# Four of seven far key shifts fetched by DMA into row buffers instead of shifted on TensorE

**Trace summary.** One profiled execution on the slowest core, in us unless ns is written; L12 is line 12 of the kernel. 1 busy time (PEld: TensorE's weight loads), 2 busy tenths in 40 slices (PEclk: granted clock), 3 DMA queues, 4 the chain that ended last, 5 costly groups with the idle time before them and its releaser, 6 DMA issues. The chain is left out here.

```text
span 1426.6 us, 22549 instructions
## 1 busy us (share of the span) xinstructions
PE 1052.3 (74%) x7056; PEld 768.2 (54%) x7056; DVE 1127.4 (79%) x1966; ACT 509.6 (36%) x1023; POOL 591.4 (41%) x444
## 2 busy tenths in 40 slices
PE   5546554564405998999578989989889998477776
PEld 4445543443302446777246666767666776365554
DVE  7879996954597777999698787979797989377776
ACT  4366666200044463333112323333423333133332
POOL 0200000008900157774454535261707081877775
PEclk9878887557757999999889999999999999789998
DMA  8245554998234014553247676867676777277665
GB/s 281 67 177 201 214 198 127 291 333 312 83 119 162 16 59 145 178 180 126 103 133 231 185 234 199 241 191 235 206 220 192 238 215 226 90 212 219 213 207 158
DMA packets 244963, 264.66 MB, mean 186 GB/s; under 512 B 22016, under 2 KB 229248, under 8 KB 242816
## 3 DMA queue, kind: packets, MB, share of 16 engines
q1 hardware_dynamic: 195808, 191.27, 43.1%
q10 hardware_dynamic: 36768, 38.54, 8.1%
q0 software_dynamic: 12288, 33.57, 7.4%
HBM read 166.57 MB, written 96.73 MB: 185 GB/s over the span
## 5 line engine op out<-in xcount | busy, mean ns | idle before, releaser
L1727 POOL TENSOR_TENSOR j_acc<-j_acc,j_pr 128x1024 f32<-128x1024 f32 x80 | 191.2, 2391 | 13.2 <-DVEq L1796 1.4
L1607 PEld LDWEIGHTS j_hp<-j_xT,j_wa 128*128 128x128 f32 x1280 | 157.1, 194 | 9.6 <-issue 5.8
L1607 PE MATMUL j_hp<-j_xT,j_wa 128*128 128x128 f32 x1280 | 157.8, 277 | 0.7 <-issue 0.6
L1880 POOL DMA_INDIRECT m_gt<-slots_out,GIDX x128 | 137.4, 1073 | 41.3 <-issue 38.7
L1107 POOL DMA_INDIRECT slots_in<-g_xr,SIDX x108 | 119.1, 1103 | 65.0 <-issue 64.3
L1727 POOL TENSOR_TENSOR j_acc<-j_pr 128x1024 f32<-128x1024 f32 x8 | 18.8, 2350 | 272.1 <-DVEq L1796 272.1
L1632 PE MATMUL j_slot<-K,SH 128*128 128x512 f32 x224 | 116.1, 636 | 20.6 <-DVE j_prod L1757 11.8
L1765 DVE TENSOR_REDUCE j_sc<-j_prod 128x32 f32<-128x1024 f32 x104 | 127.7, 1228 | 3.6
L1632 PE MATMUL j_slot<-V,SH 128*128 128x512 f32 x224 | 113.7, 627 | 19.1 <-DVE j_pr L1788 14.9
L559 PE MATMUL c_vtp<-ident,c_v 128*128 128x128 f32 x256 | 44.4, 346 | 86.2 <-DVE c_v L486 86.2
L1681 ACT COPY j_ob<-j_op 128x512 f32<-128x512 f32 x80 | 47.0, 587 | 165.5 <-PE j_op L1619 165.5
(11 more groups left out here) (301 smaller groups left out, 2428.0 us busy)
## 6 DMA issues: line engine op xcount, KB each, us to landing
j_wa<-in_L_ffn_W_dram SPq DMA_DIRECT2D x320, 128.0 KB
slots_in<-zero SPq DMA_DIRECT2D x20, 1024.0 KB, 5.9
j_xs<-slots_in SPq DMA_DIRECT2D x80, 256.0 KB, 3.3
j_wb<-in_L_ffn_W_dram SPq DMA_DIRECT2D x160, 128.0 KB, 2.7
slots_out<-j_ob ACTq DMA_DIRECT2D x80, 256.0 KB, 3.1
v_powers<-c_v SPq DMA_DIRECT2D x16, 1024.0 KB, 4.0
e_table<-padded_taps SPq DMA_DIRECT2D x32, 512.0 KB, 7.3
e_table<-v_powers SPq DMA_DIRECT2D x32, 512.0 KB, 6.4
```

The lines of the kernel that those rows point to most:

```text
L1607: last = pe.matmul(hp[b][:, i, own], WA[b][:, t, i, d, :], xT[b][:, d, own], start=(d == 0), stop=(d == KD - 1))
L1727: pool.tensor_tensor(dst, first[:], PR[n % NPR][:], ALU.add).then_inc(folded, 1)
L1880: pool.indirect_dma_start(gt[b][:, n, :], None, o_dram, bass.IndirectOffsetOnAxis(GIDX[:, j, n:n + 1], 0)).then_inc(got[b], 16)
```

**Starting point.**

| what | us |
|---|---|
| median of 3 runs | 1430.76 |
| the profiled execution's own time | 1428.41 |
| its span in the trace | 1426.6 |
| VectorE busy over the span | 1127.4 |
| TensorE busy over the span | 1052.3 |
| GpSimd busy over the span | 591.4 |
| ScalarE busy over the span | 509.6 |
| mean of one GpSimd addition of 128 x 1024 (L1727, 80 of them) | 2.391 |

**Reference program.**

```python
offsets = jnp.concatenate([jnp.zeros((1,), jnp.int32), (2 ** jnp.arange(n_pow)).astype(jnp.int32)])
pos = jnp.arange(s)[:, None] - offsets[None, :]
valid, posc = pos >= 0, jnp.clip(pos, 0)
kg, vg = kh[:, :, posc], vh[:, :, posc]                     # 8 heads of 32, s = 4096 tokens
sc = jnp.einsum('bhsd,bhskd->bhsk', qh, kg) / np.sqrt(d)
w = jax.nn.softmax(jnp.where(valid[None, None], sc, -jnp.inf), axis=-1)
tele = jnp.einsum('bhsk,bhskd->bhsd', w, vg)
```

**Patch.** Of the seven far key shifts of a head, those by 64, 128, 512 and 2048 tokens are no longer made by TensorE: four transfers on ScalarE's queue copy rows of K to lower rows of four buffers of 128 x 1024 each, those of the next head issued right after a head's exponentials. The rows that no copy writes are covered by a clearing of the buffers' first 64 partitions, done once by VectorE at the start. VectorE then does one product of 128 x 1024 instead of two of 128 x 512 for these shifts. The key shifts by 32, 256 and 1024 and all seven value shifts stay on TensorE, with the moves numbered anew (6 and 14 a head).

```diff
+    BY_DMA = [64, 128, 512, 2048]
+    BY_PE = [o for o in OFFSETS if o >= NJ and o not in BY_DMA]
+    NK, NV = 2 * len(BY_PE), 2 * (NO - NEAR)
+    PER_HEAD = NK + NV
...
-    HALVES = 2 * 14 * NH
+    HALVES = PER_HEAD * NH
...
+        KF = [k.sb(f"j_kf{i}", [P, NJ, DH]) for i in range(len(BY_DMA))]
...
             def _(act):
+                def fetch_keys(h):
+                    for i, o in enumerate(BY_DMA):
+                        act.dma_start(KF[i][o // NJ:P, :, :], K[0:P - o // NJ, h, :, :]).then_inc(kf_in[i], 16)
+
                 def exponentials(h):
                     act.wait_ge(shifted, h + 1)
                     act.activation(SC[:], SC[:], ACT.Exp, scale=SCALE).then_inc(exped, 1)
+                    if h + 1 < NH:
+                        fetch_keys(h + 1)
...
                 act.preload_act_table(ACT.Exp)
+                act.wait_ge(blank, 1)
+                fetch_keys(0)
...
+                for kf in KF:
+                    last = ve.memset(kf[0:SHIFTS[0], :, :], 0.0)
+                last.then_inc(blank, 1)
...
-                        if o >= NJ:
+                        if o in BY_DMA:
+                            i = BY_DMA.index(o)
+                            ve.wait_ge(kf_in[i], 16 * h + 16)
+                            link(ve.tensor_tensor(prod[:], q, KF[i][:], ALU.mult))
+                        elif o >= NJ:
                             for hf in range(2):
-                                n = 28 * h + pos + hf
+                                n = half_of(h, 0, o, hf)
                                 ve.wait_ge(moved, n + 1)
                                 ve.tensor_tensor(prod[:, columns(hf), :], q[:, columns(hf), :], slot[n % NSLOT][:],
                                                  ALU.mult).then_inc(taken, 1)
```

More of the change, by code:

```diff
@@ L1491, in due, with shift_of, half_of @@
         return [g for g in range(NGR) if steps[g] == t]
-    def half_step(n):
-        u = n // 2
-        return STEPS * (u // 14) + NO * (u // 7 % 2) + 2 * (u % 7)
-    HALVES = 2 * 14 * NH
+    def shift_of(n):
+        h, m = n // PER_HEAD, n % PER_HEAD
+        if m < NK:
+            return h, 0, BY_PE[m // 2], m % 2
+        return h, 1, NJ << ((m - NK) // 2), m % 2
+    def half_step(n):
+        h, which, o, hf = shift_of(n)
+        return STEPS * h + NO * which + ORDER.index(o)
+    def half_of(h, which, o, hf):
+        if which:
+            return PER_HEAD * h + NK + 2 * (OFFSETS.index(o) - NEAR) + hf
+        return PER_HEAD * h + 2 * BY_PE.index(o) + hf
+    HALVES = PER_HEAD * NH
     with Core(nc) as k:
@@ L1527, in stage_experts_and_attention @@
         moved, taken, wrapped = (k.sem(f"j_{n}") for n in ("moved", "taken", "wrapped"))
+        blank = k.sem("j_blank")
+        kf_in = [k.sem(f"j_kf_in{i}") for i in range(len(BY_DMA))]
         shifted, exped, weighed, folded = (k.sem(f"j_{n}") for n in ("shifted", "exped", "weighed", "folded"))
@@ L1622, in move @@
                 def move(n):
-                    u, hf = n // 2, n % 2
-                    h, src, i = u // 14, (K, V)[u // 7 % 2], u % 7
+                    h, which, o, hf = shift_of(n)
+                    by = o // NJ
                     if n >= NSLOT:
                         pe.wait_ge(taken, n - NSLOT + 1)
[L1628 to L1632, removed]
+                        ph, pw, po, phf = shift_of(n - NSLOT)
+                        if po == NJ and phf:
+                            pe.wait_ge(wrapped, 2 * ph + pw + 1)
+                    pe.matmul(slot[n % NSLOT][:], SH[:, SHIFTS[0] - by:SHIFTS[0] - by + P], (K, V)[which][:, h, columns(hf), :],
                               start=True, stop=True).then_inc(moved, 1)
@@ L1654, in exponentials @@
                     act.activation(SC[:], SC[:], ACT.Exp, scale=SCALE).then_inc(exped, 1)
+                    if h + 1 < NH:
+                        fetch_keys(h + 1)
                 def keep_wrap(h, which):
-                    n = 28 * h + 14 * which + 1
+                    n = half_of(h, which, NJ, 1)
                     act.wait_ge(taken, n + 1)
@@ L1758, in _ @@
                                                  ALU.mult).then_inc(taken, 1)
-                            ve.wait_ge(taken, 28 * h + pos + 2)
+                            ve.wait_ge(taken, n + 1)
                         else:
@@ L1785, in _ @@
                             for hf in range(2):
-                                n = 28 * h + 14 + pos + hf
+                                n = half_of(h, 1, o, hf)
                                 ve.wait_ge(moved, n + 1)
@@ L1789, in _ @@
                                                  ALU.mult).then_inc(taken, 1)
-                            ve.wait_ge(taken, 28 * h + 14 + pos + 2)
+                            ve.wait_ge(taken, n + 1)
                         else:
```

**Predicted.** It took VectorE to set the pace where the change acts, in the key phase, with TensorE fuller in the value phase. Terms of -3 - 2 + 3 + 1 + 5 = +4 us gave 1435 us, range 1418 to 1456.

**Effect.** Change in run time: +4.2%.

The changed kernel takes 1490.18 us (median of 4 runs, 1482.31 to 1495.51) against 1431.03 us: a ratio of 1.0416, 95% interval 1.0354 to 1.0479. It is slower by 59 us. The profiled execution took 1494.51 us, its span is 1492.8 us.

A forecast was written before the change was run, and what follows sets the result against it.

The forecast's parts named there:

- the sum (+4 us): Whole kernel: TensorE relief -3, single products -2, GpSimd's adding +3, clearing +1, transfers and issues +5 us.
- its largest term: From the value phase's start: transfers delaying expert rows and stores, plus four ScalarE issues, 4 to 8 us, summed as +5.
- VectorE sets the pace of the key phase, TensorE is the fuller engine in the value phase: Key phase: VectorE busy 34.16 of 35 us, TensorE 30.93; value phase: VectorE 17.61 of 23 us, TensorE 21.16.
- Taking 8 of 14 key moves from TensorE is worth about 3 us: Key moves: about 5 us a head off TensorE, but off VectorE's path; 3 us credited in all for TensorE running ahead.
- The rival: Value phase: TensorE's relief takes half of 38 us of move waits, about 1415 us; faster by over 0.5% given 0.22.
- Single products save 2 us and lose 3 to GpSimd's adding: VectorE: one 1.22 us product replaces two totalling 1.28, saving 2 us; the shift by 64 slows during GpSimd's adding, losing 3.
- The clearing delays the first head by 1 to 2 us: Kernel start: clearing delays the first head by 1 to 2 us, entered in the sum as +1.
- The transfers and four issues on ScalarE cost 0.5 to 1 us a head, 4 to 8 us: Burst from the value phase, 14 MB in all, DMA engines already busy 0.60 to 0.71, four issues before the next SiLU: +5 us.

The follow-up runs named there:

- the pause alone: Kernel with transfers for the first head alone, plus five ScalarE copies into an unread buffer after each of the first seven exponentials: 1470.07 us, ratio 1.0240.
- narrow rows: Changed kernel, but from the second head on each transfer copies 4 of 32 places, an eighth of the bytes: 1442.39 us, ratio 1.0068.
- spreading the transfers: Changed kernel, but the next head's four transfers issued one by one after steps 5, 10, 14 and 21 of 26: 1464.32 us, ratio 1.0213.
- four result buffers: Changed kernel, but four instead of two buffers for expert results, so ScalarE does not wait for stores: 1476.84 us, ratio 1.0335.

**Why the prediction was wrong.**

The forecast was 1435 us, likely near no change; measured were 1490 us. The direction of the sum (+4 us) was right, its largest term was short by a factor of seven to fourteen.

**Main cause.** Four transfers of 1.7 MB in all, issued by ScalarE at the start of each value phase, cost VectorE some eight us a head in two ways of about equal size. First, issuing them holds ScalarE's program for 4.4 to 6.8 us, just when the value phase needs its copies and SiLUs. With the transfers left out after the first head, and ScalarE merely made to copy for 5.35 us at that place, the seven heads lengthened by 34.0 us and the kernel took 1470 us instead of 1439. Second, one of the four transfers, of 124 rows, took 13.4 to 17.6 us to land and held up expert weights and stores. With only this transfer cut into 112 and 12 rows, the landing of the two issued behind it fell from 16.6 to 8.0 us (medians) and the kernel from 1490 to 1463 us, and the waits nearly vanished, from 22.7 to 0.4 us for weights and from 35.4 to 1.4 us for stores.

The Trainium skill, page "DMA: Bandwidth & Descriptors", section "Why a DMA increments its semaphore by 16 and not by 1", states that such a transfer uses the largest number of DMA engines up to 16 that divides its rows: 4 for 124, 14 for 126, 15 for 120, and 16 for 112 or 64. The trace agrees: after one early update of its semaphore a transfer of 124 rows has four, one of 126 rows fourteen and one of 120 rows fifteen; those of 112 and 64 rows have sixteen and no early one. In the transfers of 112 and 64 rows behind the 124, twelve of the sixteen came within 10.7 us, and four only between 9.8 and 19.1. The cut agrees too, and so does sending a shift with 120 rows by transfer in place of the one with 124, which brought the kernel to 1466 us.

**The sum as measured.** From one trace of each kernel; "the heads" is the stretch from the first exponentials to the last far value product, "the start" the one before it. TensorE's relief and the single products gave -1.7 us (heads of 495.5 us instead of 497.2, with transfers for the first head alone). ScalarE held up, with the same bytes moved, cost +29.5 (heads of 525.0 us with the 124 rows cut in two, against 495.5). The slow transfer cost +25.5 in the heads (550.5 as changed, against 525.0) and +6.3 in the start (45.7 against 39.4), the clearing +1.1 (39.4 against 38.3). Together that is 60.7 us; the medians differ by 59.

Point by point:

- *VectorE sets the pace of the key phase, TensorE is the fuller engine in the value phase.* Right, and the loss fell on the value phase: seven of them took 56.6 us more, seven key phases 3.6 us less.
- *Taking 8 of 14 key moves from TensorE is worth about 3 us, since VectorE's waits for key moves fall at the head's first shift.* Right: that wait was 21.2 us from the second head on and is 18.4. The rival, that the relief carries over into the value phase and brings 1415 us, is refuted: with the first head's transfers alone, seven value phases took 217.5 us, as before the change.
- *Single products save 2 us and lose 3 to GpSimd's adding.* Right: 1.31 us on average, 2.01 at most, against 1.28 for the two, so 1 us lost in all, as the two terms had it.
- *The clearing delays the first head by 1 to 2 us.* Right for the clearing, 1.1 us (four clearings of 0.91 us, in part in place of a wait for the first key move). But the first transfers wait for it, and the wait of 6.5 us for the second buffer was not in the sum.
- *The transfers and four issues on ScalarE cost 0.5 to 1 us a head, 4 to 8 us.* This is the step that failed: 55 us in seven heads. It judged the bytes by the DMA engines' mean busy share, and gave the four issues no price of their own. Bytes and mean share were not what counted: with the 124 rows cut in two, the same bytes in the same burst, TensorE waits 0.4 us for weights, 0.6 before the change, so what hurt there was one transfer's shape. And the four issues took 4.4 to 6.8 us; four single stores before the change, at 0.37 us each, would have taken 1.5. That this time becomes VectorE's wait was not seen.

**Why 5 us of ScalarE cost VectorE nearly as much.** ScalarE was busy a third of the time, so it looked free. But the order of its list puts the copies that release PSUM slots, the copies of expert results and the SiLU right behind the exponentials. TensorE's list holds the next value moves behind the expert outputs, which wait for ScalarE's copy of the ones before. So the pause passes through TensorE to VectorE, the engine that sets the end. TensorE waited more there, and its granted clock was lower: 0.81 to 0.91 in the seven value phases, after the change and with the pause alone, where it was 0.94 to 1.00 before. How much of the loss that carried was not separated. There is some slack: with rows narrowed to an eighth, ScalarE issued for about 2.8 us a head, and the heads took 12 us more in all, less than 2.8 us each.

**Whose queue.** With the same transfers issued by GpSimd the kernel took 1454 us. The same page of the Trainium skill, section "Issuing engines are not separate DMA queues", says that issuing from several engines only saves the sequencer's time to start a DMA, "which is usually small relative to the DMA itself". Here it weighed more: holding ScalarE for 5.35 us a head, with no transfer of keys in flight, cost 34 us, since others wait for what stands behind it in the list. The 36 us that GpSimd's queue gave back are not all issue time, since the transfers of 124 rows also landed after 7.9 to 10.5 us there instead of 13.4 to 17.6.

**Open.** Whether an issue is long because earlier transfers are still in flight was not isolated: narrow rows shorten it, spreading the transfers too, to 0.67 us. The place in the burst is not enough, since the first head's four, with no load issued by SyncE beside them, were issued in 3.5 us. Why weights and stores were still late with the transfers on GpSimd's queue (waits of 12.3 and 13.0 us, heads of 512.7 us against 495.5) is not known. How far the waits for stores are part of the slow transfer's cost (four result buffers brought 13 us) was not separated further. That the loss left with the 124 rows cut is ScalarE's time rests on its likeness to the pause (heads of 525.0 and 529.5 us); a version with the 124 rows cut and the issues taken off ScalarE was not run.

**What to carry to other kernels.**

A transfer costs the engine that issues it, not only the DMA engines: look at what stands behind the issue in that engine's list and who waits for it, not at its busy share. Before moving work to transfers, look at each one's row count; one of 124 rows cost 28 us here that 112 and 12 rows did not. Relief for an engine is worth only what the sequence lets through: TensorE was busy 22 us less, and that made the heads 1.7 us shorter, measured with the later heads' transfers left out.

**What the runs showed of the hardware.**

- Issues of 0.25 to 0.5 MB from ScalarE took 0.53 to 0.9 us when spread out (1.42 at most in the first head) and up to 3.52 us behind others of a later head's burst; from GpSimd they took 0.53 to 0.61 us each.
- SyncE's issuing slowed too: four weight loads that take 1.8 us to issue elsewhere took 7.25 us in one burst.
- The 124 rows from ScalarE's queue landed after 13.4 to 17.6 us in the burst and 10.9 to 12.4 us when issued apart, with one early and four late semaphore updates each. The transfers of 112 and 64 rows behind them landed after 16.6 us (median); with the 124 cut into 112 and 12 after 8.0; with 120 rows in place of the 124, all three after 9.6.
